# A nearest-neighbour search loop: weights doubled ahead of a block's gathers, and differences and squares in two halves within one block

## The diff under test

GpSimd's order becomes: weights of b + 2, gathers of b, difference of b. Before it doubles weights it waits for the squares of block b - 2. The difference is two instructions of eight candidates each; each half waits for its own two gathers, and has a count of its own for ScalarE. ScalarE squares both halves of block b - 2 in its pass over block b: the first behind `seed(b, 4)`, the second behind `seed(b + 1, 0)`.

```diff
-        zg_sem = [sem(f"zg_sem{q}") for q in range(2)]
+        zg_sem = [[sem(f"zg_sem{q}{half}") for half in range(2)] for q in range(2)]
...
-                    sp.wait_ge(diff_done, b - 1)
+                    sp.wait_ge(diff_done, 2 * (b - 1))
...
             def square_diff(b, q, half):
-                act.wait_ge(diff_done, b + 1)
+                act.wait_ge(diff_done, b * 2 + (half + 1))
...
-            def rank(b, q, older=True, old=True, following=True):
+            def rank(b, q, old=True, following=True):
                 begin_fours(b, q, 0)
                 seed(b, 4)
-                if older:
-                    square_diff(b - 3, 1 - q, 1)
+                if old:
+                    square_diff(b - 2, q, 0)
                 seed(b, 6)
                 begin_fours(b, q, 1)
                 if following:
                     seed(b + 1, 0)
                 if old:
-                    square_diff(b - 2, q, 0)
+                    square_diff(b - 2, q, 1)
                 if following:
                     seed(b + 1, 2)
...
             def difference(b, q, n):
 
-                pool.wait_ge(zg_sem[q], n * (16 * TOPK))
                 pool.wait_ge(zi_sem[q], n * 16)
-                pool.tensor_tensor(zg[q], zg[q], zi[:, q:q + 1, :].to_broadcast([P, 4 * TOPK, D]), ALU.subtract
-                                   ).then_inc(diff_done, 1)
+                for half in range(2):
+                    c = slice(2 * TOPK * half, 2 * TOPK * (half + 1))
+                    pool.wait_ge(zg_sem[q][half], n * (8 * TOPK))
+                    pool.tensor_tensor(zg[q][:, c, :], zg[q][:, c, :],
+                                       zi[:, q:q + 1, :].to_broadcast([P, 2 * TOPK, D]), ALU.subtract
+                                       ).then_inc(diff_done, 1)
...
-            with pool.Fori(0, NB // 2 - 1) as g:
+            def candidates(b, q, n, old=True):
+
+                if old:
+                    pool.wait_ge(diff_squared, b - 1)
+                pool.wait_ge(scores_done, b * NS + NS)
+                double(b + 2, q)
+                gather_pairs(b, q, range(TOPK))
+                difference(b, q, n)
+
+            for q in range(2):
+                candidates(q, q, 1, False)
+            with pool.Fori(1, NB // 2 - 1) as g:
                 for q in range(2):
-                    gather_pairs(g * 2 + q, q, range(TOPK))
-                    pool.wait_ge(scores_done, g * (2 * NS) + NS * (q + 1))
-                    double(g * 2 + (q + 2), q)
-                    difference(g * 2 + q, q, g + 1)
+                    candidates(g * 2 + q, q, g + 1)
```

More of the change, by code:

```diff
@@ L867, in _ @@
             for b in range(2):
[L868 to L871, removed]
+                rank(b, b, False)
+            with act.Fori(1, NB // 2 - 1) as h:
                 for q in range(2):
@@ L887, in _ @@
                 first_of_second(v)
-            square_diff(NB - 3, 1, 1)
             for q in range(2):
@@ L1378, in gather_pairs @@
                                             bass.IndirectOffsetOnAxis(ap=gidx[:, q, k:k + 1], axis=0)
-                                            ).then_inc(zg_sem[q], 16)
+                                            ).then_inc(zg_sem[q][k // 2], 16)
             def difference(b, q, n):
-                pool.wait_ge(zg_sem[q], n * (16 * TOPK))
                 pool.wait_ge(zi_sem[q], n * 16)
-                pool.tensor_tensor(zg[q], zg[q], zi[:, q:q + 1, :].to_broadcast([P, 4 * TOPK, D]), ALU.subtract
-                                   ).then_inc(diff_done, 1)
+                for half in range(2):
[4 more added lines that the diff above has]
+                                       ).then_inc(diff_done, 1)
             pool.wait_ge(z_lo_ready, 1)
@@ L1391, in _ @@
             pool.wait_ge(z_lo_ready, NS)
-            with pool.Fori(0, NB // 2 - 1) as g:
+            def candidates(b, q, n, old=True):
[8 more added lines that the diff above has]
+            with pool.Fori(1, NB // 2 - 1) as g:
                 for q in range(2):
-                    gather_pairs(g * 2 + q, q, range(TOPK))
-                    pool.wait_ge(scores_done, g * (2 * NS) + NS * (q + 1))
-                    double(g * 2 + (q + 2), q)
-                    difference(g * 2 + q, q, g + 1)
+                    candidates(g * 2 + q, q, g + 1)
             for q in range(2):
+                pool.wait_ge(diff_squared, NB - 3 + q)
                 gather_pairs(NB - 2 + q, q, range(TOPK))
```

## What the kernel has to compute

```python
z = leaky_relu(_lap_mul(A, x) @ W1 + b1, 0.1)
sq = jnp.sum(z * z, axis=-1)
d2 = jnp.maximum(sq[:, None] + sq[None, :] - 2.0 * (z @ z.T), 0.0)
S = jnp.exp(-jnp.sqrt(d2 + 1e-10) / 2.0)
ranks = jnp.argsort(jnp.argsort(-S, axis=-1), axis=-1)
A2 = jnp.where(ranks < 4, S, 0.0) + A
out = _lap_mul(A2, x) @ W2 + b2
return _layernorm(x + out, axis=-1)
```

## Baseline

| what | value |
|---|---|
| time, median of 3 | 2972.62 us (2970.69 to 2989.86) |
| profiled execution, own time | 2968.17 us |
| profiled execution, span | 2966.3 us |
| mean granted TensorE clock over the span | 0.927 of full speed |
| busy over the span: TensorE, VectorE, ScalarE, GpSimd | 87%, 77%, 59%, 43% |
| 1400 to 1500 us, in the search: the same four | 85.62, 75.42, 64.61, 54.67 us of 100; clock 0.91 |
| one gather's issue on GpSimd (L1377), 1200 to 2150 us | 950 ns, four a block |
| one difference on GpSimd (L1385), 128x2048 | 4598 ns, one a block |
| one square on ScalarE (L828), 128x128 | 294 ns, 16 a block |
| one seed, one copy on ScalarE (L844, L821) | 1029 and 1025 ns; four and two a block |

### One profiled run, no edit

One profiled execution on the slowest core, in us unless ns is written; L12 is line 12 of the kernel. 1 busy time (PEld: TensorE's weight loads), 2 busy tenths in 40 slices (PEclk: granted clock), 3 DMA queues, 4 the chain that ended last, 5 costly groups with the idle time before them and its releaser, 6 DMA issues.

```text
span 2966.3 us, 31868 instructions
## 1 busy us (share of the span) xinstructions
PE 2572.6 (87%) x9616; PEld 1778.4 (60%) x9684; DVE 2297.9 (77%) x2026; ACT 1745.9 (59%) x3652; POOL 1265.8 (43%) x757
## 2 busy tenths in 40 slices
PE   2579899999998978888888888888849999999997
PEld 2234344456676656566565566565538877778876
DVE  6556646568998967777777777777769999999998
ACT  1333242144555756666666666666657887888886
POOL 0000000000000125555555555555538988888985
PEclk7789999999999989989998999898979999999999
DMA  9999999999998842222222222222249999999996
GB/s 404 421 422 422 421 421 421 406 384 403 400 380 335 318 179 61 68 66 61 74 61 60 74 61 65 69 61 62 73 151 384 392 401 396 400 401 405 408 401 257
DMA packets 165678, 789.95 MB, mean 266 GB/s; under 512 B 20369, under 2 KB 61522, under 8 KB 83026
## 3 DMA queue, kind: packets, MB, share of 16 engines
q1 hardware_dynamic: 128594, 700.66, 58.9%
q0 software_dynamic: 28672, 83.92, 9.6%
q10 hardware_dynamic: 8320, 4.19, 0.5%
HBM read 776.08 MB, written 12.62 MB: 266 GB/s over the span
## 4 chain that ended last, share of the span: by engine, by line
PE 42%; DMA 18%; DVE 14%; issue 12%; POOL 8%; ACT 5%; POOLq 0%; DVEq 0%; SPq 0%; ACTq 0%
PE ps L576 12%; PE ps L667 12%; DMA quarter<-at 9%; PE ps L530 9%; DMA quarter<-an 8%; PE ps L552 7%; DVE idx L1130 5%; DVE quarter_part L1209 4%; POOL zg L1377 3%; POOL ystage L1377 3%; POOL zst L1370 2%; ACT quarter_part L883 1%; PE ps L672 1%; DVE ring L1119 1%; DVE part L975 1%
## 5 line engine op out<-in xcount | busy, mean ns | idle before, releaser
L667 PE MATMUL ps<-z_hi,zst 128*128 128x512 f32 x2048 | 830.5, 474 | 150.6 <-POOL zst L1370 146.9
L1119 DVE TENSOR_TENSOR ring<-ps,ring 128x1024 f32<-128x1024 f32 x384 | 469.0, 1221 | 265.2 <-PE ps L672 253.9
L576 PE MATMUL ps<-quarter_part,q_hi 128*128 128x512 f32 x2048 | 635.7, 392 | 23.0 <-DVE quarter_part L1209 17.2
L1209 DVE TENSOR_TENSOR quarter_part<-quarter,quarter_part 128x2048 fp32r<-128x2048 f32 x256 | 597.1, 2373 | 30.3 <-ACT quarter_part L883 19.9
L530 PE MATMUL ps<-quarter,Y 128*128 128x512 f32 x1216 | 548.4, 613 | 44.5 <-DMA quarter<-at 41.0
L667 PEld LDWEIGHTS ps<-z_hi,zst 128*128 128x128 f32 x2048 | 431.6, 211 | 246.3 <-issue 165.0
L883 ACT ACTIVATE quarter_part<-quarter 128x2048 fp32r<-128x2048 f32 x256 | 490.3, 1919 | 143.3 <-DMA quarter<-at 115.2
L576 PEld LDWEIGHTS ps<-quarter_part,q_hi 128*128 128x128 f32 x2048 | 383.3, 188 | 110.5 <-issue 25.5
L530 PEld LDWEIGHTS ps<-quarter,Y 128*128 128x128 f32 x1216 | 237.9, 197 | 347.7 <-issue 343.7
L667 PE MATMUL ps<-z_lo,zst 128*128 128x512 f32 x1024 | 433.7, 424 | 0.0
L715 ACT ACTIVATE quarter<-quarter 128x1024 f32<-128x1024 f32 x168 | 176.0, 1048 | 405.4 <-DMA quarter<-an 405.2
(11 more groups left out here) (138 smaller groups left out, 3150.6 us busy)
## 6 DMA issues: line engine op xcount, KB each, us to landing
quarter<-at SPq DMA_DIRECT2D x528, 1024.0 KB, 9.0
quarter<-an SPq DMA_DIRECT2D x112, 1024.0 KB, 22.8
U<-xt SPq DMA_DIRECT2D x2, 2048.0 KB, 9.6
z_dram<-part ACTq DMA_DIRECT2D x8, 512.0 KB, 3.6
ztmp<-z_dram SPq DMA_DIRECT2D x64, 64.0 KB, 1.8
q_dram<-Y SPq DMA_DIRECT2D x8, 512.0 KB, 5.3
U<-x SPq DMA_DIRECT2D x8, 512.0 KB, 10.4
out<-ystage SPq DMA_DIRECT2D x8, 512.0 KB, 9.7
```

The source lines that it names most:

```text
L576: mm = pe.matmul(ps[:, pair + c, :], w[:, j * BS + 2 * k + b, :], quarter_part[:, a, b, c * CH:(c + 1) * CH], start=(j + k + b == 0 and a ...
L667: mm = pe.matmul(ps[:, pair + c, :], zst[:, q % 2, w, :], v[:, cols], start=(t == 0 and cc % 2 == 1), stop=(t == 2 and cc % 2 == 0), skip_ ...
L1119: dve.tensor_tensor(rows[q][:, g, :], ps[:, 2 * t:2 * t + 2, :].rearrange("p c i -> p (c i)"), rows[q][:, g, :], ALU.max).then_inc(folded, 1)
L1209: dve.tensor_tensor(quarter_part[:, LO2[v % len(LO2)], :, :], quarter[:, RAW2[v % len(RAW2)], :, :], quarter_part[:, HI2[v % len(HI2)], :, ...
```

## Measured

Run time went down by 7.7%.

| | before | after |
|---|---|---|
| median, same set of runs | 2976.92 us | 2750.69 us (2738.86 to 2756.48) |
| ratio | | 0.923, 95% interval 0.9185 to 0.9275 |
| profiled execution, own time | 2968.17 us | 2756.48 us |
| profiled execution, span | 2966.3 us | 2754.6 us |
| mean granted TensorE clock | 0.927 | 0.957 |

The two traces place the gain. The 64 index searches, one a block, are a clock of the search loop; these lines give, for the kernel before and then for the changed one, count, shortest, median and longest ns, and first and last start.

What follows compares the result with a forecast made beforehand. The prediction took VectorE's 13.1 us plus semaphore hops, 13.6 us a block, as the bound, beside TensorE's floor of 13.0. 3.3 us x 60 blocks = 198 us; 2972.6 - 198 = 2775, forecast as 2780 us, range 2755 to 2855.

Steps and rivals of the forecast that it cites:

- TensorE's wait and its clock: Search loop: TensorE's 2.36 us wait for doubled weights and 1.8 us of 1.2 GHz matmuls, per block, should both go.
- the slow matmuls behind it: First nine matmuls after TensorE's wait for weights: 0.43 us each against 0.233 at 2.4 GHz, 1.8 us a block.
- VectorE's 13.1 us of work: Per search block: six folds of 1.22 us, one maximum of 2.30, one search of 2.29, about 1.2 of small operations.
- some hops between engines: Semaphore hops in each search block, said to raise VectorE's 13.1 us to 13.3 to 13.6 us.
- 16.95 - 2.36 - 1.8 us: Search block time less TensorE's weight wait and its slow-clock loss: 12.8 us, called TensorE's own floor (56 matmuls, 13.0).
- ScalarE's wait: ScalarE waits for GpSimd's half difference before squaring; about 1 us of slack before seeding the fourth pair, so little cost.
- 3.3 us x 60 blocks: Search loop: saving per block at 13.6 us a block, over 60 blocks, 198 us in all.
- The way to the other side: ScalarE waits for GpSimd, seeds late, TensorE stops mid-block at low clock: 4.2 plus 0.5 us, about 3000 us; slower 0.03.
- its milder form: Short TensorE stop with slow matmuls back in each search block: 15.3 us a block, 2870 us; no separate chance given.

## Afterwards

### Why the prediction was right in kind and short in size

**The main cause of the outcome.** Each block of the search cost 16.93 us before and 13.49 us after; over the 63 steps between 64 blocks that is 216 us, which is the whole gain of the two profiles (212 us of span). Two edits make it together: doubling the next weights ahead of the gathers, and the half differences with ScalarE's new order of squares. Doubling the next weights ahead of the gathers ends TensorE's stop for them; this alone, with nothing else changed, took 2893.6 us, a ratio of 0.975, a third of the gain. The halves alone, with the weights back behind the gathers, gave 0.999, nothing. Together they gave 0.923, because the halves shorten a ring through GpSimd's difference, which sets the pace only once TensorE's wait for weights is gone.

**TensorE's wait and its clock: right.** The prediction said that a 2.36 us stop for weights and the slow matmuls behind it would both go. They did: the wait is not in the list of waits any more, and the granted clock from 1400 to 1500 us went from 0.91 to 1.00 of 2.4 GHz. With the halves kept and the weights put back, the stop came back at 2.31 us a block, and with it 16.91 us a block.

**What bounds the block afterwards: right number by luck, wrong reason.** The prediction took 13.6 us, VectorE's 13.1 us of work and some hops between engines. Neither is the bound: with only VectorE's negation of the candidates moved behind the index search, the block took 13.00 us, TensorE was busy 99.84 us of 100 and VectorE 94.92. No run shows a price for the hops. What made 13.49 of it in the changed kernel is a ring through GpSimd that the prediction did not see. The negation, 0.17 us of work, is held until GpSimd's difference ends and takes 0.60 us; the index search stands behind it, the next gathers behind that, and the next difference behind those. A bound set too high (VectorE with hops, 0.6 us above the 13.00) and a term missing (the held negation, 0.49 us) nearly cancelled.

**What the halves do: the step that failed.** The prediction's sum, 16.95 - 2.36 - 1.8 us, credits the whole gain to doubling the weights ahead. It said of the halves that they let ScalarE square earlier and that this costs little; it gave them no gain and asked only whether ScalarE's wait would hurt. But the weights ahead alone took the block only from 16.93 to 15.72 us, 1.2 us of the 3.4. ScalarE does wait for a half difference, 64.5 us in 52 blocks, and it costs nothing: the block runs at 13.00 us with that wait still there. With the weights ahead the halves bring the other two thirds of the gain, for a reason that the prediction does not have. A whole difference cannot start before the last gather has landed, 2.8 us after its issue; a first half runs in that time, so the difference ends 5.2 us behind the last issue and not 7.5, 2.3 us sooner; the block fell by 2.2 us, from 15.72 to 13.49. With the weights ahead and the difference whole, the negation took 2.5 us in each block, the ring closed at 15.72 us, and TensorE stopped for a fold instead of for its weights. With the negation then moved out of the way, the same whole difference gave 13.41 us a block and 2753.8 us. The half differences and ScalarE's new order were not run apart from each other; that last run has the old order and comes within 3 us of the change, so neither half differences nor the new order are needed for that time once the negation is out of the way.

**The sum.** Predicted 3.3 us x 60 blocks = 198 us; measured 3.44 us x 63 = 216 us in the traces. The block gave 0.14 us more than I said and I left out three blocks: 8 + 10 us. The medians lie 226 us apart, and most of the other 10 us lies in which executions are compared: against the median of 13 later executions of the kernel before, 2968.57 us, the gain is 218 us. The forecast of 2780 us also stands 5 us above its own sum. The range's foot of 2755 us, only 20 us below the sum of terms with such errors, was too near; the changed kernel's own executions span 2739 to 2756 us.

**The way to the other side.** It was to be a stop of TensorE in mid-block that brings the low clock back. Nothing of it is in the changed kernel, whose stops are 0.36 us a block. Something like its milder form (15.3 us a block, 2870 us) is what the weights ahead did by themselves, by another path: with the old order of squares TensorE stopped some 2 us a block for a fold, behind the held negation and not behind ScalarE's wait, and the granted clock was 0.91 to 0.97 in stretches of 100 us.

### What to carry to other kernels

When a wait is taken out of a loop, draw the next ring and see which short instruction of one engine will now lie beside a long one of GpSimd: here 0.17 us of VectorE, held by a subtraction, put 15.7 us in place of 13.4 into every block. Run each part of a two-part change alone before crediting one of them: here one part was worth 2.5%, the other nothing, both 7.7%. A small operation with slack, moved past the place where it meets the long one, can be worth as much as splitting the long one: with the weights ahead, moving the negation by one position took 140 us off, and the halves with ScalarE's new order 143 us. With both, the move took 0.49 us more out of each block, some 30 us in all.

### What the runs showed of the hardware

Two of VectorE's small SBUF-to-SBUF operations were held to the end of the arithmetic that GpSimd had running. The 128x16 negation ended 0.03 and 0.04 us behind GpSimd's subtraction, after 2.63 us (whole difference) and 0.55 us (half), against 0.16 us alone. With the weights ahead, whole differences and the late negation, a 128x4 copy ended 0.03 us behind a doubling of weights of 0.41 us and took 0.37 us, against 0.16 us alone; the copy just ahead of it kept 0.16 us beside the same doubling, and why is not shown. Folds (one input in PSUM), the maximum and the index search were not held: 1218, 2295 and 2285 ns, with one of GpSimd's operations beside them or not.

The Trainium skill, page "SBUF — State Buffer", section "Who interferes with whom", says that VectorE and GpSimd share one pair of ports, that `copy` and `tensor_scalar` can enter a mode that needs it, and that whichever comes second fully blocks until the first has finished. This case agrees, with the 2.63 us above and the end 0.03 us behind the difference. That the mode is what the negation used is the page's reading; the runs show only who was held and until when.
